# Output stage of a convolution and Nyström attention kernel: similarities by pairs of heads on row tiles, network results on column tiles

**Profiler page.** One profiled execution on the slowest core, in us unless ns is written; L12 is line 12 of the kernel. 1 busy time (PEld: TensorE's weight loads), 2 busy tenths in 40 slices (PEclk: granted clock), 3 DMA queues, 4 the chain that ended last, 5 costly groups with the idle time before them and its releaser, 6 DMA issues.

```text
span 953.5 us, 34970 instructions
## 1 busy us (share of the span) xinstructions
PE 811.6 (85%) x14618; PEld 580.7 (61%) x14618; DVE 613.5 (64%) x2279; ACT 430.2 (45%) x937; POOL 316.1 (33%) x497
## 2 busy tenths in 40 slices
PE   3169888898899879799899899899999998998975
PEld 2045555555656554597767667767767768767552
DVE  3147686777777742478757666666667577487452
ACT  0024453455445451255445546545545545555433
POOL 1334454655655720200600701502403404206114
PEclk9679998999999979899999999999999999999987
DMA  4422232222322210201011010010010010010000
GB/s 136 106 56 57 58 82 74 67 55 76 89 55 69 78 57 1 67 1 47 3 29 41 3 46 25 4 46 25 2 47 25 2 46 25 2 47 3 23 2 22
DMA packets 86052, 40.54 MB, mean 43 GB/s; under 512 B 56748, under 2 KB 77740, under 8 KB 85932
## 3 DMA queue, kind: packets, MB, share of 16 engines
q1 hardware_dynamic: 85932, 38.80, 15.0%
HBM read 15.46 MB, written 15.21 MB: 32 GB/s over the span
## 4 chain that ended last, share of the span: by engine, by line
PE 40%; DVE 14%; POOL 2%; issue 1%; SPq 0%; ACT 0%; DVEq 0%; DMA 0%; POOLq 0%
PE psum L1163 19%; PE psum L1253 6%; PE psum L1202 4%; PE psum L1208 4%; PE psum L1219 2%; POOL o_t L1598 2%; DVE dt L1408 2%; PE psum L1249 1%; PE psum L1260 1%; DVE e L1436 1%; DVE mx L1435 1%; DVE bst L1455 1%; DVE st L1397 1%; DVE t L1452 1%; PE psum L1233 1%
## 5 line engine op out<-in xcount | busy, mean ns | idle before, releaser
L1163 PEld LDWEIGHTS psum<-dt,s2c 64*64 64x64 f32 x3072 | 114.1, 134 | 43.4 <-issue 43.3
L1163 PE MATMUL psum<-dt,s2c 64*64 64x80 f32 x3072 | 127.3, 233 | 15.0 <-DVE et L1410 15.0
L1315 ACT ACTIVATE s2c<-psum 128x256 f32<-128x256 f32 x192 | 73.8, 384 | 139.4 <-PE psum L1163 137.4
L1163 PE MATMUL psum<-st 64*64 64x80 f32 x3072 | 127.5, 235 | 2.0 <-DVE st L1426 1.4
L1163 PEld LDWEIGHTS psum<-st 64*64 64x64 f32 x3072 | 115.8, 137 | 18.0 <-issue 15.7
L1597 POOL TENSOR_TENSOR seen<-ones 128x1 f32<-128x1 f32 x16 | 3.1, 194 | 372.2 <-DVE o_t L1444 372.2
L1408 DVE SCALAR_TENSOR_TENSOR dt<-st,psum 128x256 f32<-128x256 f32 x192 | 79.2, 412 | 34.4 <-ACT s2c L1315 34.3
L1322 ACT ACTIVATE st<-psum 128x256 f32<-128x256 f32 x160 | 59.8, 384 | 54.0 <-PE psum L1163 52.3
L496 PE MATMUL psum<-pad,wconv 64*64 64x256 f32 x1152 | 78.1, 416 | 0.0
L1202 PE MATMUL psum<-klblk,b_q 128*128 128x512 f32 x128 | 68.2, 636 | 10.2 <-DVE e L1436 10.2
L891 ACT ACTIVATE e<-psum,nm 128x256 f32<-128x256 f32 x128 | 50.2, 475 | 56.6 <-DVE nm L753 56.2
(11 more groups left out here) (198 smaller groups left out, 1604.9 us busy)
## 6 DMA issues: line engine op xcount, KB each, us to landing
xs<-in_x SPq DMA_DIRECT2D x16, 256.0 KB, 3.6
q_dram<-qsb SPq DMA_DIRECT2D x16, 256.0 KB, 2.0
v_all<-v_s SPq DMA_DIRECT2D x16, 256.0 KB, 3.6
y_all<-y_s SPq DMA_DIRECT2D x16, 256.0 KB, 3.5
a_dram<-a_st SPq DMA_DIRECT2D x16, 256.0 KB, 3.4
aw<-a_dram SPq DMA_DIRECT2D x64, 64.0 KB, 2.4
b_q<-q_dram SPq DMA_DIRECT2D x16, 256.0 KB, 2.8
out<-fin SPq DMA_DIRECT2D x8, 512.0 KB, 3.3
```

Source lines behind the costliest of these rows:

```text
L1163: ins = eng.matmul(ps_p[q][r, i * SG:(i + 1) * SG], lhs[r, un, pr.start + i, 0:LM], rhs[r, un, pr.start + i, :], start=True, stop=True, sk ...
L1315: eng.activation(s2c[:, un, pr, :], src[:, :, 0:LM], ACT.Copy, scale=0.25).then_inc(s_s2, 1)
```

**Starting point.**

- median of 3 runs: 951.51 us (949.2 to 952.15)
- the profiled execution: 955.19 us
- its span, first to last instruction: 953.5 us
- mean granted TensorE clock: 0.953 of full
- TensorE busy: 811.6 us (85%)
- VectorE busy: 613.5 us (64%)
- ScalarE busy: 430.2 us (45%)
- GpSimd busy: 316.1 us (33%)
- chain that ended last: TensorE: 40% of the span
- chain that ended last: VectorE: 14% of the span

**Task.**

```python
x = x + conv3x3_grouped(group_norm(x)) + bias          # x: 32 x 16 x 16 x 128, 8 groups
t = to_tokens(x)                                        # 32 x 256 x 128
t = t + attn(ln(t))
t = t + ffn(ln(t))

def attn(x):                                            # 8 heads of 16, 64 landmarks
    nx = ln(x) * ln_g + ln_b
    q, k, v = split(nx @ w_qkv); q = q * 16 ** -0.5
    q_l, k_l = means over groups of 4 tokens            # 64 landmarks
    attn1 = softmax(q @ k_l.T)                          # 256 x 64 per head
    attn2 = softmax(q_l @ k_l.T); attn3 = softmax(q_l @ k.T)
    out = attn1 @ pinv(attn2, 6 iterations) @ (attn3 @ v) + conv_along_tokens(v, 33 taps)
    return x * omega + out @ w_out + b_out

def ffn(x):                                             # per token
    a, b = first index above 0.5 of four windows of 16 columns
    h = seven 40 x 40 layers over (a, b, op), relu between
    return x + 2 * one_hot(round(clip(h))) * mask       # in two windows of 16 columns
```

**Patch.** The similarities are computed by pair of heads in place of token tile. A pair's 32 channels are one row tile, so two pairs are multiplied at once, each into its bank, with four token tiles of 128 columns side by side; pairs 0 and 1 come in slot 0, pairs 2 and 3 in slot 5, for both units. What follows (maxima, exponential, transposes, product, normalisation) goes by pair with the same shapes; the second pair of each half comes one slot after the first. GpSimd spreads the keys over two heads of a pair in place of eight heads. The slots from the transposes of the output to the decoding move back by one; the feature transposes and the network stay. The network's last layer, 96 columns of which 3 are read, becomes four column tiles of 3 columns. The ScalarE functions change only from tile to pair; a semaphore of its own says that the last results were read, and another one that the projection was added.

```diff
@@ -1015,12 +1016,12 @@
         dt = sb("dt", [P, 2, PU, SG])
         et = sb("et", [P, 2, PU, D])
         wblk = sb("wblk", [P, 2, PU, OW])
-        klblk = sb("klblk", [P, 2, 2, HEADS, LM])
+        klp = sb("klp", [P, 2, 2, 2, LM])
         b_q = sb("b_q", [P, 2, UC])
-        e1 = sb("e1", [P, 2, 2, HEADS * LM])
-        e1t = sb("e1t", [P, 2, 2, HEADS * LM])
-        mx1 = sb("mx1", [P, 2, 2, HEADS])
-        ri = sb("ri", [P, 2, UT, PAIRS, 2])
+        e1 = sb("e1", [P, 2, 2, UT * 2 * LM])
+        e1t = sb("e1t", [P, 2, 2, UT * P])
+        mx1 = sb("mx1", [P, 2, 2, UT * 2])
+        ri = sb("ri", [P, 2, PAIRS, UT, 2])
         o_t = sb("o_t", [P, 2, UT, C])
         o_c = sb("o_c", [P, 2, UC])
         t2 = sb("t2", [P, 2, UT, C])
@@ -1085,20 +1086,23 @@
         s_os = sem("out_stored")
         s_z = sem("b_zeroed")
         s_zp = sem("net_zeroed")
+        s_ty = sem("projection_added")
+        s_seen = sem("results_read")
 
         GROUPS = NU // 2
         SLOTS = 4 * ITERS
 
 
-        SIM = ((0, 1, 4, 5), (0, 1, 4, 5))
+        SIM = ((0, 5), (0, 5))
+        CHUNK = ((0, 1, 5, 6), (0, 1, 5, 6))
         EXP, TRANSPOSE, ATTN_COPY, ATTN, NORM_O = 1, 2, 2, 3, 3
-        O_SLOT, PROJECT, ADD_Y, NORM = (10, 10), (11, 11), (11, 12), (14, 14)
-        DECODE, FEATURES = 15, 17
+        O_SLOT, PROJECT, ADD_Y, NORM = (11, 11), (12, 12), (12, 13), (15, 15)
+        DECODE, FEATURES = 16, 17
         NET = (18, 19, 20, 21, 22, 23)
 
-        def tile_at(un, slot, step=0):
-
-            return [t for t in range(UT) if SIM[un][t] + step == slot]
+        def pair_at(un, slot, step=0):
+
+            return [p for p in range(PAIRS) if CHUNK[un][p] + step == slot]
 
         quarter = [(q // 2, slice(PAIRS * (q % 2), PAIRS * (q % 2) + PAIRS)) for q in range(4)]
         ps_p = bank[0:4]
...
@@ -1190,34 +1194,37 @@
                         if q % 2 == 1:
                             between(2 + q // 2)
 
-                def sim1(g, un, t):
-                    if t == 0:
+                def sim1(g, un, half):
+                    if half == 0:
                         eng.wait_ge(s_ql2[un], g * 16 + 16)
                         eng.wait_ge(s_kb[un], g + 1)
-                    if t == 1:
-
-                        nth(eng, s_sub[un], g, UT, 0)
-                    if t >= 2:
-                        nth(eng, s_on[un], g, UT + 1, t - 2)
-                    eng.matmul(ps_b[un][t % 2][:, :], b_q[:, un, t * P:(t + 1) * P], klblk[:, un, t // 2, :, :],
-                               start=True, stop=True).then_inc(s_sm[un], 1)
-
-                def attn1_by_landmark(g, un, t):
-                    nth(eng, s_e1[un], g, UT, t)
-                    for p in range(PAIRS):
-                        ins = eng.transpose(ps_b[un][t % 2][:, p * P:(p + 1) * P], e1[:, un, t % 2, p * P:(p + 1) * P],
-                                            ident[:, :])
+                        if g > 0:
+                            eng.wait_ge(s_seen, g)
+                    else:
+                        nth(eng, s_on[un], g, PAIRS + 1, 1)
+                    for t in range(UT):
+                        for b in range(2):
+                            r = slice((2 * half + b) * CT, (2 * half + b + 1) * CT)
+                            ins = eng.matmul(ps_b[un][b][:, t * P:(t + 1) * P], b_q[r, un, t * P:(t + 1) * P],
+                                             klp[r, un, t // 2, :, :], start=True, stop=True, skip_group_check=True)
+                            if t == UT - 1:
+                                ins.then_inc(s_sm[un], 1)
+
+                def attn1_by_landmark(g, un, p):
+                    nth(eng, s_e1[un], g, PAIRS, p)
+                    for t in range(UT):
+                        ins = eng.transpose(ps_b[un][p % 2][:, t * P:(t + 1) * P], e1[:, un, p % 2, t * P:(t + 1) * P], ident[:, :])
                     ins.then_inc(s_t1[un], 1)
 
-                def attn1_w(g, un, t):
-                    nth(eng, s_t1c[un], g, UT, t)
-                    if t == 0:
+                def attn1_w(g, un, p):
+                    nth(eng, s_t1c[un], g, PAIRS, p)
+                    if p == 0:
                         eng.wait_ge(s_wb[un], g + 1)
-                    for p in range(PAIRS):
+                    for t in range(UT):
                         for j in range(P // CT):
-                            rows = slice(p * P + j * CT, p * P + (j + 1) * CT)
-                            ins = eng.matmul(ps_b[un][t % 2][j * CT:(j + 1) * CT, p * OW:(p + 1) * OW],
-                                             e1t[:, un, t % 2, rows], wblk[:, un, (t // 2) * PAIRS + p, :],
+                            rows = slice(t * P + j * CT, t * P + (j + 1) * CT)
+                            ins = eng.matmul(ps_b[un][p % 2][j * CT:(j + 1) * CT, t * OW:(t + 1) * OW], e1t[:, un, p % 2, rows],
+                                             wblk[:, un, (t // 2) * PAIRS + p, :],
                                              start=True, stop=True, skip_group_check=True)
                     ins.then_inc(s_o[un], 1)
 
@@ -1257,19 +1264,22 @@
                     nth(eng, s_hc[half], g, LAYERS - 1, LAYERS - 2)
                     src = (ha, hb)[(LAYERS - 2) % 2]
                     for t in range(HALF):
-                        ins = eng.matmul(ps_b[half][1][:, t * WIDE:(t + 1) * WIDE], src[:, half, t * P:(t + 1) * P],
-                                         wide(fwl[:, :]), start=True, stop=True, skip_group_check=True)
+                        for j in range(P // CT):
+                            rows = slice(t * P + j * CT, t * P + (j + 1) * CT)
+                            ins = eng.matmul(ps_b[half][1][j * CT:(j + 1) * CT, t * PACK:(t + 1) * PACK],
+                                             src[:, half, rows], fwl[:, :], start=True, stop=True,
+                                             skip_group_check=True)
                     ins.then_inc(s_hl[half], 1)
 
                 def output(g, slot):
 
                     for un in range(2):
-                        for t in tile_at(un, slot):
-                            sim1(g, un, t)
-                        for t in tile_at(un, slot, TRANSPOSE):
-                            attn1_by_landmark(g, un, t)
-                        for t in tile_at(un, slot, ATTN):
-                            attn1_w(g, un, t)
+                        if slot in SIM[un]:
+                            sim1(g, un, SIM[un].index(slot))
+                        for p in pair_at(un, slot, TRANSPOSE):
+                            attn1_by_landmark(g, un, p)
+                        for p in pair_at(un, slot, ATTN):
+                            attn1_w(g, un, p)
                         if slot == O_SLOT[un]:
...
@@ -1428,29 +1438,30 @@
                         if q % 2 == 1:
                             between(2 + q // 2)
 
-                def less_max(g, un, t):
-                    src = ps_b[un][t % 2][:, :].rearrange("p (h m) -> p h m", h=HEADS)
-                    mx = mx1[:, un, t % 2, :]
-                    nth(eng, s_sm[un], g, UT, t)
+                def less_max(g, un, p):
+                    src = ps_b[un][p % 2][:, :].rearrange("p (n m) -> p n m", m=LM)
+                    mx = mx1[:, un, p % 2, :]
+                    nth(eng, s_sm[un], g, PAIRS, p)
                     sim[un].done(eng.tensor_reduce(mx, src, AX.X, ALU.max))
-                    eng.tensor_tensor(e1[:, un, t % 2, :].rearrange("p (h m) -> p h m", h=HEADS), src,
-                                      mx.rearrange("p (h o) -> p h o", o=1).broadcast_to([P, HEADS, LM]), ALU.subtract)\
+                    eng.tensor_tensor(e1[:, un, p % 2, :].rearrange("p (n m) -> p n m", m=LM), src,
+                                      mx.rearrange("p (n o) -> p n o", o=1).broadcast_to([P, UT * 2, LM]), ALU.subtract)\
                        .then_inc(s_sub[un], 1)
 
-                def norm_o(g, un, t):
-                    src = ps_b[un][t % 2][:, 0:PAIRS * OW].rearrange("p (k c) -> p k c", c=OW)
-                    nth(eng, s_o[un], g, UT, t)
-                    steps_o.done(eng.reciprocal(ri[:, un, t, :, :], src[:, :, 2 * D:2 * D + 2]))
+                def norm_o(g, un, p):
+                    src = ps_b[un][p % 2][:, 0:UT * OW].rearrange("p (t c) -> p t c", c=OW)
+                    nth(eng, s_o[un], g, PAIRS, p)
+                    steps_o.done(eng.reciprocal(ri[:, un, p, :, :], src[:, :, 2 * D:2 * D + 2]))
                     eng.tensor_tensor(
-                        o_t[:, un, t, :].rearrange("p (k h d) -> p k h d", k=PAIRS, h=2),
-                        src[:, :, 0:2 * D].rearrange("p k (h d) -> p k h d", h=2),
-                        ri[:, un, t, :, :].rearrange("p k (h o) -> p k h o", o=1).broadcast_to([P, PAIRS, 2, D]),
+                        o_t[:, un, :, p * 2 * D:(p + 1) * 2 * D].rearrange("p t (h d) -> p t h d", h=2),
+                        src[:, :, 0:2 * D].rearrange("p t (h d) -> p t h d", h=2),
```

(54 more changed lines are left out.)

**Outcome.** Run time went down by 0.97%.

The changed kernel takes 946.19 us, the one before 954.75 us on the same chips (medians of 17 runs each): ratio 0.9903, 95% interval 0.9878 to 0.9928. It is faster by about 1%, some 9 us, where 26 us were forecast, and 946 us lies above the range of 908 to 941 us. The two profiled spans differ by only 4.5 us (953.5 and 949.0 us). In them the seven full turns of the output stage became 7.4 us shorter; the first similarities came 2.5 us later (at 432.6 instead of 430.1 us), and the last group took 54.9 instead of 54.5 us, at a granted clock of 0.72 instead of 0.83.

The account below looks back on a forecast made before the run. The prediction took TensorE to bound the kernel where the change acts. From 951.5 us it took 22 for similarities, 6 for the subtraction wait and 7 for network results, and added 8 for later decoding: 925 us, range 908 to 941 us.

Parts of the forecast that it names:

- Where the kernel was said to be bound: Output stage: TensorE busy for 85 to 94% of most stretches, so work taken from it should show almost in full.
- The similarities: Output stage, similarity matmuls on TensorE: two 32-row tiles at a time take them from 68 to 43 us; 22 us gain counted.
- The wait for the subtraction: Output stage: TensorE's wait for the first tile's subtraction goes, some 10 us in all; 6 us gain counted.
- The results of the network: Network's last layer on TensorE: column tiles need 5.4 us instead of 12.7 for 384 records; 7 us gain.
- The later decoding: Ahead of the feature transposes: decoding one slot later adds 1.0 us of waiting in each of eight groups; 8 us loss.
- The other side: Similarities: short row tiles don't overlap, 150 ns a record, 77 us in all, kernel about 957 us; chance of slower 0.04.
- The sum: Whole kernel: 951.5 - 22 - 6 - 7 + 8, about 925 us; chance of faster by over 0.3% was 0.93.

**Why the prediction was wrong.**

**Where the kernel was said to be bound.** The step that failed is the first one: TensorE is busy for 85 to 94% of most stretches, so work taken from it should show almost in full. That share is an average. With 29.2 us less TensorE work in the profile the span fell by 4.5 us, and TensorE stood idle for 24.7 us more. By the medians the kernel went from 954.8 to 946.2 us where 925 were forecast. The main cause of the small gain is this: behind the similarities the chain of maximum (0.68 us), subtraction (0.69 us) and exponential (0.63 us) sets the start of the transposes, and TensorE's wait for it went from 1.4 to 17.6 us. The evidence is the same cut in both kernels. With the maximum taken over 8 of 64 landmarks, which takes 30 us of reductions off VectorE, the changed kernel gained 17 us (928.8 us) and the kernel before only 9 us (945.6 us), and the difference between the two kernels grew from 8.6 to 16.8 us. Making the similarities 11.8 us slower again, by not alternating row tiles, raised the median by only 4.4 us and shortened that wait by 6.2 us. In the last group, which has no iteration beside it, the time from the first similarity to the first output transpose is 22.6 us before and 22.8 us after the change, and 18.6 and 18.5 us with the short maximum. It can't separate the two engines: the granted clock of this stretch was 0.92, 0.70, 1.00 and 0.91, and with only the results changed the same stretch took 21.4 us at 1.00.

**The similarities.** The mechanism was right and its size was too low. Two row tiles at a time were forecast to take the similarities from 68 to 43 us, of which 22 us of gain were counted; measured were 68.2 us before and 32.9 us after, 35.3 us less. The forecast divided the first stage's 141 ns for 256 columns by that stage's own full-height matmul, 442 ns for 512, and applied the ratio to the output stage's dearer one of 529 ns; its 0.55 ns a column taken as it stands would have given 36 us. What saves the time is that two matmuls run at once: in a burst with the row tiles in turn two records start 5 to 7 ns apart and the next two 112 ns after them, and 32 records took 2.05 us; with four token tiles in a row on the same row tile they took 2.82 us. The Trainium skill, "TensorE: Matmul & The Clock Gate", section "Part 3: Packing small matmuls — row/col tiling", says that a weight load overlaps running matmuls only when the row group differs. The trace doesn't show that limit: on the same row tile too each weight load starts 2 to 3 ns after the matmul before it, and the next matmul follows after 106 to 112 ns, as it does for 128 columns at full height (109 ns).

**The wait for the subtraction.** Its end was counted as a gain of 6 us. It did go (10.2 us to none), but as the maximum and the subtraction stay, the wait moved on to the exponential, GpSimd's addition to the output (5.9 to 10.8 us) and the state of the iteration (1.4 to 10.9 us). TensorE's waits of the output stage rose from 44.0 to 65.5 us in all, so of this term no gain is seen; no run took it by itself.

**The results of the network.** A gain of 7 us was forecast and was right: 12.7 us of TensorE became 5.9, and with this part alone the kernel took 948.5 us, ratio 0.9934 (0.9906 to 0.9961), about 6 us less. So it makes up more than half of the whole change's gain. At this place a turn ends in a chain through TensorE, and the time shows.

**The later decoding.** 8 us were set against it, and putting normalisation and decoding one slot earlier in the changed kernel gained 9 us (937.2 us, ratio 0.9795). The size was nearly right, the picture was not, so the agreement is in part luck. The prediction had only more waiting in it. The wait for the features grew from 10.1 to 26.2 us while 15.0 us of waiting for the iteration's terms vanished, and in five of seven turns the clock fell to half (1.2 GHz) for a moment; over seven turns the stretch from the feature transposes to the results took 128.5 instead of 122.4 us, and 123.3 us with the decoding back in its slot. From projection to features VectorE is busy for 10.6 of 11 us in both kernels, and the TensorE work that moved out of it brought nothing; with three of four token tiles not normalised, 1.35 us of VectorE less a turn, the stretch from the output transposes to the feature transposes lost 5.0 us in seven turns. The Trainium skill, "TensorE: Matmul & The Clock Gate", section "HAM oscillation — how this bites in real kernels", describes waits after which the next burst runs at the low clock. The trace agrees in five of seven turns, with 1.85 us for a block that takes 1.32 us at full clock, behind a wait of 2.64 us; in the other two, waits of 2.65 and 2.64 us were followed by full clock.

**The other side.** The danger named was that short row tiles don't overlap and cost 150 ns a record, with about 957 us as the time; the terms given, 951.5 + 9 - 6 - 7 + 8, make 955.5. With the row tiles in turn a record cost 32.9 / 512 = 64 ns, and without alternation 44.7 / 510 = 88 ns, in part because the tiles still overlap where the order passes from one to the other, so that did not happen.

**The sum.** Forecast were 35 us of gain and 8 of loss. With the decoding back in its slot the kernel is 19.6 us faster by its ratio, against a forecast of 35 for that case. So about 15 us are missing from the gross gain although 13 us more TensorE work went than was counted, and the price of the decoding, 9 instead of 8 us, explains next to nothing of the miss. How these 15 us divide between the wait for the exponential, the wait for the state and the clock of the last group was not separated.

**What to carry to other kernels.**

A high busy share doesn't make the saving of an engine worth its full time: ask for each place what comes right behind the removed work, and how long that chain runs; here 2 us of VectorE and ScalarE behind each block decided. A change of order that a saving needs has to be priced together with it: one slot for a decoding cost as much as the whole change brought. And cutting the suspected chain by the same amount in both kernels shows cheaply which of them it bounds.

**What the runs showed of the hardware.**

A matmul of 128 columns on one row tile of 32 channels was no cheaper by itself than one at full height: on the same tile neighbours start 106 to 112 ns apart, at full height 109 ns. The gain is that two on different row tiles run at once. By whole bursts, 4 records of 512 columns at full height took 1.98 us, 0.97 ns a column; 32 records of 128 columns with two row tiles in turn 2.05 us, 0.50 ns a column; and 32 records in the order without alternation 2.82 us, 0.69 ns a column, where 32 times 111 ns would be 3.6 us: the records behind each change of row tile ran beside the last ones of the tile before.

The half clock came after waits of some 2.6 us in some turns and not in others: a wait of 2.64 us was followed by it at 541 us, one of 2.65 us at 609 us was not. Where it fell, decided its price: the kernel before had three such short stretches within its turns, at 672, 740 and 808 us, each just ahead of the feature transposes, where VectorE is busy for 96% of the time; the first came behind a wait of 1.98 us. These turns took 67.7 to 67.8 us from similarities to similarities, and the two turns just ahead of them, without a half clock, 67.7 us.
